# Taking out the rules that hold GpSimd's drives back in a chunked selective-scan block

**Trace summary.** The page is one execution under the profiler, slowest core; times in us unless marked ns, Lnnn a source line. Parts: engine busy times, 40 slices in busy tenths (PEclk is TensorE's granted clock), DMA queues, the critical chain, the costliest instruction groups (busy, mean ns, idle before and its releaser), DMA issues. The chain is left out here.

```text
span 1168.2 us, 16884 instructions
## 1 busy us (share of the span) xinstructions
PE 930.0 (80%) x5128; PEld 684.4 (59%) x5128; DVE 1024.8 (88%) x953; ACT 882.7 (76%) x1351; POOL 751.3 (64%) x444
## 2 busy tenths in 40 slices
PE   6677758888878898779888888788987797776688
PEld 4356545756556575656656565565746566465477
DVE  1689999998999989998998989999899889789964
ACT  5675848978697986888688886879869687597753
POOL 1666687755687657876587556876677756766430
PEclk9768979899989999899998999899989899899899
DMA  4334443434444444334444444544454343343300
GB/s 175 118 118 144 134 151 127 130 120 127 134 142 135 124 125 148 120 122 148 123 132 127 126 119 139 134 130 126 126 145 120 123 136 121 113 130 116 119 28 10
DMA packets 82520, 145.58 MB, mean 125 GB/s; under 512 B 8880, under 2 KB 17328, under 8 KB 82352
## 3 DMA queue, kind: packets, MB, share of 16 engines
q1 hardware_dynamic: 82480, 145.08, 40.4%
HBM read 141.90 MB, written 3.15 MB: 124 GB/s over the span
## 5 line engine op out<-in xcount | busy, mean ns | idle before, releaser
L1481 POOL TENSOR_TENSOR drive<-du,b_sb 128x1024 f32<-128x1024 f32 x240 | 587.3, 2470 | 267.1 <-DVE hc L1134 214.4
L1119 DVE TENSOR_TENSOR_SCAN state<-decay,drive 128x1024 f32<-128x1024 f32 x256 | 578.5, 2276 | 37.0 <-ACT decay L833 20.8
L833 ACT ACTIVATE decay<-delta,amat 128x510 f32<-128x510 f32 x480 | 309.2, 680 | 71.7 <-DVE state L1119 70.9
L461 PE MATMUL yT<-wt,hc 128*128 128x128 f32 x1920 | 271.2, 304 | 97.3 <-DVE hc L1134 97.2
L1134 DVE TENSOR_TENSOR hc<-state,c_sb 128x2048 f32<-128x2048 f32 x120 | 323.2, 2694 | 10.8 <-PE yT L461 10.6
L461 PEld LDWEIGHTS yT<-wt,hc 128*128 128x128 f32 x1920 | 249.9, 158 | 123.9 <-DVE hc L1134 98.0
L559 PE MATMUL bank<-h2T,wt 128*128 128x512 f32 x222 | 134.6, 710 | 42.1 <-DVE acc L1174 21.9
L410 PE MATMUL bank<-hT,wconv 128*128 128x512 f32 x256 | 122.2, 626 | 9.5 <-ACT y L841 8.1
L565 PEld LDWEIGHTS bank<-wt,g 128*128 128x128 f32 x864 | 99.8, 192 | 16.4 <-ACT g L911 11.3
L565 PE MATMUL bank<-wt,g 128*128 128x128 f32 x864 | 103.9, 277 | 5.3 <-ACT g L911 3.7
L559 PEld LDWEIGHTS bank<-h2T,wt 128*128 128x128 f32 x222 | 41.1, 221 | 85.6 <-DVE acc L1174 29.3
(11 more groups left out here) (224 smaller groups left out, 1152.9 us busy)
## 6 DMA issues: line engine op xcount, KB each, us to landing
b_sb<-bc_rows SPq DMA_DIRECT2D x256, 256.0 KB, 3.7
c_sb<-bc_rows SPq DMA_DIRECT2D x256, 256.0 KB, 3.6
wt<-wpack SPq DMA_DIRECT2D x1, 2304.0 KB, 11.6
x_in<-x_l SPq DMA_DIRECT2D x8, 256.0 KB, 3.8
x<-x_l SPq DMA_DIRECT2D x7, 256.0 KB, 2.9
out_l<-acc SPq DMA_DIRECT2D x7, 256.0 KB, 2.9
bc_rows<-xdbl SPq DMA_DIRECT2D x16, 64.0 KB, 1.6
wt<-wpack SPq DMA_DIRECT2D x1, 966.0 KB, 6.5
```

What stands on the lines that cost most here:

```text
L461: last = nc.tensor.matmul(yT[:, s, k * P:(k + 1) * P], hc[:, n % HB, k, s * P:(s + 1) * P], ident, start=False, stop=(n == NS - 1 and k == ...
L833: nc.scalar.activation(seqs(decay, r)[:, k, :, here], delta[:, d, k, :].rearrange("p (b t) -> p b t", b=CB)[:, :, here], ACT.Exp, scale=am ...
L1119: nc.vector.tensor_tensor_scan(state[:, n % SB, :][:, rng], decay[:, n % DRING, :][:, rng], drive[:, r, :][:, rng], 0.0, ALU.mult, ALU.add ...
L1481: nc.gpsimd.tensor_tensor(seqs(drive, r), du[:, d].rearrange("p k (b t) -> p k b t", b=CB), b_sb[:, r, :].rearrange("p (b t) -> p b t", b= ...
```

**Timings so far.**

- time, median of three: 1165.96 us
- profiled execution, own time: 1170.01 us
- its span in the profile: 1168.2 us
- VectorE (DVE) busy: 1024.8 us, 88%
- TensorE (PE) busy: 930.0 us, 80%
- ScalarE (ACT) busy: 882.7 us, 76%
- GpSimd (POOL) busy: 751.3 us, 64%
- scan, L1119: 256 of 2276 ns, 37.0 us idle before them
- granted clock of TensorE: 0.915

**Task.**

```python
h = _layernorm(x) * (1 + ca) + sa
x = x + ga * 0.5 * (mamba(h, forward) + flip(mamba(flip(h), backward)))
h = _layernorm(x) * (1 + cb) + sb
x = x + gb * moe(h)                       # 8 experts, top 2

# the scan in mamba: 256 channels, 16 states
dA = jnp.exp(d_t[:, :, None] * A)
h = h * dA + (d_t * u_t)[:, :, None] * B_t[:, None, :]
y_t = jnp.einsum('bdn,bn->bd', h, C_t)
```

**Patch.** The table `BESIDE`, the function `clear_of` that turns a rule into a semaphore and a value, and the wait that drew on them are taken out. A drive then waits for its `b_sb`, for `du` at the first state of a pass, and for scan t-4. All other tables, the rings and the arithmetic are as they were.

```diff
-BESIDE = {0: "1", 1: "2", 2: "3", 3: "2", 5: "3", 8: "3+", 9: "3", 10: "3+", 11: "3+", 13: "3", 14: "3+", 15: "2", 18: "1+", 19: "3+", 20: "1", 21: "3+", 22: "3", 23: "3+", 24: "2+", 25: "2", 26: "2+", 27: "2", 28: "2", 30: "3", 31: "2"}
...
-            def clear_of(t, s, i, beside, with_side):
-                at = s - beside - 1
-                c = i - 1 if at >= 0 else i - 2
...
-                if with_side and pieces:
-                    piece = pieces[-1]
-                    if piece == "ln1":
-                        return norm_s, norm_base(c + 2) + 2 * TT
-                    if piece == "res":
-                        return norm_s, norm_base(c + 3)
-                    if piece == "route":
-                        return route_s, ROUTE * (c + 1)
-                    if piece == "recip":
-                        return recip_s, c + 1
-                    return comb_s, NE * TT * c + TT * (int(piece[4:]) + 1)
-                return hc_done, t - beside - 1
-
             def drive_step(i, t, q, d, n, head):
                 r = n % RING
                 pool.wait_ge(b_loaded[r], 16 * (NS // RING * q + n // RING + 1))
                 if n == 0:
                     pool.wait_ge(du_done, q + 1)
                 if head >= RING:
                     pool.wait_ge(scan_done, t - RING + 1)
-                rule = BESIDE.get(NS * d + n, "0")
-                if rule != "0" and head > RING:
-                    pool.wait_ge(*clear_of(t, NS * d + n, i, int(rule[0]), rule[1:] == "+"))
```

More of the change, by code:

```diff
@@ L1441, in du_step @@
                 nc.gpsimd.tensor_tensor(du[:, d], delta[:, d], u[:, d], ALU.mult).then_inc(du_done, 1)
-            def clear_of(t, s, i, beside, with_side):
-                at = s - beside - 1
-                c = i - 1 if at >= 0 else i - 2
-                last_table = isinstance(i, int) and i == NCH - 1 and at >= 0
-                pieces = [p for p in (DVE_LAST if last_table else DVE_SIDE).get(at % NSTEP, "").split()
-                          if p[0] != "t" and not (last_table and p in NEXT) and (p == "ln1" or not isinstance(c, int) or c >= 0)]
-                if with_side and pieces:
-                    piece = pieces[-1]
-                    if piece == "ln1":
-                        return norm_s, norm_base(c + 2) + 2 * TT
-                    if piece == "res":
-                        return norm_s, norm_base(c + 3)
-                    if piece == "route":
-                        return route_s, ROUTE * (c + 1)
-                    if piece == "recip":
-                        return recip_s, c + 1
-                    return comb_s, NE * TT * c + TT * (int(piece[4:]) + 1)
-                return hc_done, t - beside - 1
             def drive_step(i, t, q, d, n, head):
```

**Outcome.** Slower: a run takes 0.52% more time than it did.

The kernel after took 1171.54 us (median), the kernel before 1165.96 us: a ratio of 1.0052, 95% interval 1.0035 to 1.0068. It is slower by about half a per cent.

A forecast was written before the change was run, and what follows sets the result against it. VectorE was taken to bound the kernel. Per chunk, 1.85 + 2.4 - 2.07 - 0.4 = 1.8 us longer, 0.5 back; eight chunks gave about 10 us more, 1175 us, range 1159 to 1194.

The forecast's parts named there:

- A lock decides; waiting outside or inside is the same: VectorE's hc and GpSimd's drive: whichever starts first finishes; a released drive waits inside its instruction as long as outside before.
- Drive 18, released at once, costs the hc of step 16 1.85 us: Second half of a chunk: drive 18 follows drives 16 and 17, runs until 644.3, and the hc of 642.44 loses 1.85 us.
- The burst that held up the hc of step 20 dissolves and gives 2.07 us back: The three drives begun at 653.51 no longer delay the hc at 658.30, since the first ran earlier: 2.07 us back.
- Six later delays of 0.4 us, 2.4 us in all: After the burst's place, drives released by odd scans end about 0.4 us late for hc, about six times, against one today.
- The first half stays, and 0.5 us a chunk comes back as fewer waits for drive and decay: First half of a chunk unchanged, GpSimd being behind and rules already met; fewer waits for drive and decay return 0.5 us.
- the rhythm of two drives to two scans: With the ring of four full, two drives take 4.74 us against two scans' 4.4, so drives end about 0.4 us late.
- a loss, a return and a string of small delays: Second half of a chunk: 1.85 us lost at drive 18, 2.07 returned by the burst, six delays totalling 2.4 us.

**Why the forecast of about 10 us more was right in its direction and partly wrong in its steps.**

**The main cause.** The kernel is 0.52% slower because GpSimd, no longer held, catches up in one burst of six drives (16 to 21) behind the last piece of its routing work, `wexp`, and the third drive of that burst meets the hc of step 16: the two exclude each other, and the hc stands still until the drive ends. This hc took 3.94 us instead of 2.27 in each middle chunk but one (4.17 there). Its delay is not VectorE's alone: TensorE idles 4.55 us instead of 2.88 and then runs the sum at a granted clock of 0.54 (3.52 us instead of 1.97), ScalarE waits 3.2 us longer for its next expert piece, which stands behind that sum (6.99 us instead of 3.77), and the decay of step 22 comes late. Steps 16 to 21 took 27.1 us instead of 24.5 to 25.0. This chain is borne out chunk by chunk: in the 42 middle chunks of seven traces (all but that of the kernel with the rule of drive 18 alone put back), steps 16 to 21 took 24.35 to 24.6 us where that wait of ScalarE was 3.8 us, 25.1 to 25.5 where it was 5.1 to 5.5, 26.2 to 26.5 at 6.3 to 6.5, 27.0 to 27.3 at 7.0 to 7.3, and 28.3 at 8.4. With only the three rules that keep drives 18, 19 and 20 off the hc of steps 16 and 18 put back, the kernel took 1161.4 us, 0.49% below the kernel before (interval 0.25 to 0.73%). So the change is two changes of opposite sign: taking out those three rules costs 1.0% (by the two ratios, each against its own runs of the kernel before: 1.0052 / 0.9951 = 1.010), and taking out the other 22 wins 0.5%. The rule of drive 18 is not enough by itself: with it alone put back the meeting moved to the hc of step 18, steps 16 to 21 still took 27.1 us, and the kernel was at 1171.3 us beside 1167.6 of the kernel before. What the rules of drives 19 and 20 are worth apart was not measured.

**A lock decides; waiting outside or inside is the same.** Right. The drives grew from 2.47 to 3.04 us while the mean hc stayed at 2.69, although GpSimd no longer waited for hc ahead of its instructions. The Trainium skill ("SBUF — State Buffer", "Who interferes with whom") says that a VectorE instruction with two inputs in SBUF contends with a GpSimd instruction that reads SBUF, that the port pair they share is an exclusive lock, and that issue order decides who blocks. For hc and drive the traces agree: 2.27 us alone, up to 4.47 us behind a drive, and drives up to 4.44 us behind an hc. For the scan, which also reads two SBUF operands, they do not: 256 scans took 2.255 to 2.292 us. In 121 of them a drive had begun more than 0.3 us earlier and ran on; they took 2.279 us in the mean, the others 2.276. There the measurement decides.

**Drive 18, released at once, costs the hc of step 16 1.85 us.** Right: 1.67 us. This was the forecast's best step, read from when two drives ended and when hc began.

**The burst that held up the hc of step 20 dissolves and gives 2.07 us back.** The local reading was right and its value wrong; this is the first term of the sum that failed. The hc of step 20 did fall from 4.34 to 2.27 us, but the scan of step 22 cannot start before its decay, and ScalarE has the silu pieces of u and z ahead of that. In the kernel before, the slow hc of step 20 lay almost wholly in this slack. With that meeting alone taken out of the kernel before, by holding drive 22 until the hc of step 20 is done, this hc took 2.27 us, step 21 grew from 2.20 to 4.12 us, and the stretch was at best 0.15 us shorter (24.35 us where before had 24.50). That kernel did take 1162.2 us beside 1167.6, but the gain lies in other stretches and no run says why.

**Six later delays of 0.4 us, 2.4 us in all.** Wrong in size. The hc of steps 22 to 30 together went from 11.89 to 12.33 us a chunk, 0.44 more. Drives that are ahead wait for the load of b_sb instead (47.1 us in all, up to 6.3 at a time), and the scans wait for decay, so that the two engines seldom stand in the rhythm of two drives to two scans from which the 0.4 was taken; this reading of the cause is argued from the rows and not tested by a run.

**The first half stays, and 0.5 us a chunk comes back as fewer waits for drive and decay.** Wrong both times. Steps 0 to 15 became 0.6 to 1.3 us shorter (among them the hc of step 12, 2.68 to 2.40). Ahead of the scans the waits for a drive did fall, from 7.6 to 2.6 us in all, but those for a decay rose from 20.8 to 34.2. The return came where the forecast had none: steps 22 to 31 became 1.1 to 1.35 us shorter in place of about 2 us longer, nearly all of it in step 26, where the wait of the expert piece comb4 for TensorE fell from 3.79 to 2.37 us. What brings this return was not isolated. Removing the rules is not needed for it: with all 25 kept and comb1 moved ahead of the hc of step 16, which also makes steps 16 to 21 late, step 26 was as short (8.1 us) in five of six chunks. Nor is the lateness enough: with the rule of drive 18 alone taken out the stretch was as late, and step 26 took 9.2 us or more in five of six.

**The clock of TensorE** was in no term of the forecast; it made 1.55 us of the 3.2 us of delay at ScalarE. What it can cost without any meeting is seen in one chunk of the kernel before: with the hc of step 16 undisturbed at 2.27 us but the sum behind it at a clock of 0.50 (3.68 us), steps 16 to 21 took 26.4 us instead of 24.5.

The forecast counted 1.25 us a chunk from a loss, a return and a string of small delays. The rows say a loss of 2.1 to 2.6 and returns of 2.0 to 2.4, elsewhere. That the 9 us between the forecast time and the kernel before lay near the measured 5.6 us is partly luck. Still open: the six middle chunks of the traces differ by only about 1 us between before and after. The rest of the 5.6 us must lie in the first and last chunks and in how often a run takes which pattern; the last chunk took 138.1 and 133.6 us in two traces of the same kernel before and 136.4 in after, so two traces cannot place it. That the three rules are worth 1.0% rests on the run times and not on this split.

**What to carry to other kernels.**

When two engines lock each other out, do not count the meetings: ask of each one what waits for the delayed instruction. Here a meeting of 2.07 us in the slack of another engine's chain cost its stretch 0.15 us at most, and one of 1.67 us that left TensorE idle reached ScalarE at 3.2 us. A table of holds may have a few entries that earn everything, here three of 25; put back those that guard the head of a chain, together with their neighbours, since a burst kept from one place can land on the next.

**What the runs showed of the hardware that was not expected.**

TensorE's granted clock made a short delay longer. After 2.88 us of idleness the sum of sixteen matmuls took 1.97 us at clock 1.00; after 3.92 us it took 3.20, after 4.55 us 3.52 at clock 0.54, and after 4.57 us 3.57. The length of the idle stretch alone does not decide it: in one chunk of the kernel with three rules put back the same sum took 3.32 us at clock 0.56 after 2.89 us of idleness, and 1.97 us in four others after 2.81 to 2.89.

The lock between hc and a drive does not extend to the scan: the 121 scans of the kernel after that began with a drive under way took 2.279 us in the mean, the others 2.276.
